# A float32 decoder layer on eight cores: cast halves placed by tables, one more unit in plain float32, and rstd by GpSimd's power

## The chip, the cores and the metric

The kernel runs on the 8 cores of one Trainium2 chip. Each core computes one of the eight sequences, without talking to the others. A time is the device time in microseconds (us) of the slowest core, and a kernel's time is the median of its runs.

A core has TensorE (PE in the profile: matmuls, PEld its weight loads), VectorE (DVE), ScalarE (ACT), GpSimd (POOL) and SyncE (SP), which here issues the DMAs. Each engine runs its own list of instructions strictly in the order in which it is written; between engines there are only semaphores.

## The reference

For one sequence of 128 rows and 512 columns (three residual blocks, each followed by a layer norm, all float32):

```python
# 1. linear attention with decay, 32 heads of 128
qkv  = silu(x @ qkv_w.T);  scores = (q k^T) * decay;  y = scores v
y    = norm_w * y * rsqrt(mean(y * y) + 1e-5)
x    = layernorm(x + (sigmoid(x @ gate_w.T) * y) @ out_w.T)
# 2. cross attention, 32 query heads on 8 key heads, rotary positions, mask
q, k, v = x @ Wq, ctx @ Wk, ctx @ Wv
x    = layernorm(x + softmax(mask(rope(q) rope(k)^T / sqrt(128))) v @ Wo)
# 3. gated FFN with integer weights, hidden width 1376
x    = layernorm(x + (silu(s1 * x @ w_gate.T) * (s2 * x @ w_up.T)) @ w_down.T * s3)

layernorm(x) = (x - mean(x)) / sqrt(var(x) + 1e-5)
```

The reference scans the first attention in blocks of 32 with a state; the kernel does the same sum for all 128 rows at once with one decay table per head.

## The kernel before, in words

**Units.** All weights are cut into units of 512 rows by 512 columns (1 MB, four chunks of 128 rows). `UNITS` is the list in the order of use: for each of the 8 groups of four heads ("q", g), ("k", g), ("v", g), ("gate", g), and between them ("out", g - 1); then ("kx", 0), ("out", 7), ("vx", 0), ("vx", 1); then ("qx", 0) to ("qx", 7) with ("kx", 1) and the ("outx", i) among them; at last the FFN's nine units. SyncE loads them in this order into a ring of 8 slots (`load_unit`, L371 to L382); the load of unit n waits until unit n - 8 is used up. The first four units come in pieces (`PIECES`).

**Casts.** A float32 product is made of three products in the faster type float32r: `w_hi` is the weight rounded by a ScalarE copy (`hi_of`, L420 to L429), `w_lo` what is left, subtracted by VectorE (`lo_of`, L663 to L672); TensorE adds `x_hi w_hi + x_hi w_lo + x_lo w_hi`, 12 matmuls for a unit. Both casts go by halves of a unit (two chunks), half number 2n and 2n + 1 for unit n. Units in `WHOLE` (nine of them, L110) are multiplied in plain float32 by 4 matmuls and need no cast; the trace has such a matmul as two records (`raw` in its operands).

**Order of the casts.** ScalarE and VectorE do the casts between their other work. In each place of their lists a call `ahead(name)` or `up_to(until)` casts all halves up to a number that is not yet done. Before, that number comes from formulas over the unit's number (`lo_until` and `hi_until`, L148 to L156), with steps in `LO_STEPS`, and in the cross attention from `LO_PLAN` and `HI_PLAN` (L141 to L145). So the halves stand in pairs, and in about the same place of each group.

**A head group of the first attention.** TensorE projects q, k, v and gate, turns (transposes) q and k in between, then scores, the output product of the group before, and `y_ps` = scores times v (`times_v`, L1151). ScalarE does silu, copies, `square` and the gate's tanh; VectorE copies `k_t`, makes `probs` (scores times decay, L835), `z` (`gate_y`), `y` (`scale_z`) and `y_lo` (`z_lo`). `z` waits for `square`, TensorE's turn of z waits for `z`.

**Cross attention.** VectorE rotates each ("qx", i) (`cosed`, `sined`, `rotated`, L842 to L867), caps the scores by the mask, takes the row maximum, and after ScalarE's exponentials scales the rows (`normalise`, L913); TensorE turns `rotated` and `pb`, makes scores and the product with v. The layer norm's 1/std of the rows is multiplied into the cosines of q (L889, L890), so the projections only wait for the centred x.

**rstd, four times** (rms norm and three layer norms). VectorE has the variance (`var_done`), ScalarE takes Sqrt of it plus epsilon (`sqrt_var`, L467), with its table loaded by hand ahead of it (L546, L614, L649) and another one after it; VectorE takes the reciprocal and one Newton step (`newton_step`, L719 to L724), and multiplies by `inv` and `newton` in one operation. In a layer norm x is centred first (`centre`, L749). The last one centres 512 columns at once and scales two halves, each of which goes out by its own DMA (L396 to L398).

**Second layer norm.** The last output unit is multiplied by halves of its columns into two banks (`by_columns`); VectorE adds them to x and takes statistics side by side (`add_sides`), and TensorE fills the time with `keep_clock` (2 matmuls of zeros) and turns the centred x (`turn_x`).

Of the kernel before, what the change touches and what calls it, by code (L numbers as in the profile page):

```python
# [26 lines left out]
P = 128  # L27
# [51 lines left out]
def _turns():  # L79
# [7 lines left out]
    for i in range(1, GROUPS + 2):  # L87
# [4 lines left out]
        if i == 4:  # L92
# [17 lines left out]
WHOLE = {UNIT[name] for name in (("q", 0), ("k", 0), ("out", GROUPS - 1), ("outx", 0), ("outx", 1), ("outx", 6),  # L110
                                   ("outx", GROUPS - 1), ("qx", 0), ("kx", 1))}
# [9 lines left out]

COLUMN_PARTS = {1: COLUMN_HALVES, 2: COLUMN_HALVES, 3: [slice(0, DIM)]}


def is_whole(name):
    return UNIT[name] in WHOLE
# [7 lines left out]
def wholes_before(kind, g):  # L134
# [6 lines left out]
LO_PLAN = [UNIT[name] for name in (("kx", 1), ("qx", 4), ("outx", 0), ("outx", 1), ("outx", 2), ("outx", 3),  # L141
                                   ("outx", 5), ("outx", 6))]
HI_PLAN = [UNIT[name] for name in (("qx", 4), ("outx", 0), ("outx", 1), ("outx", 2), ("outx", 3), ("outx", 5),
                                   ("outx", 6), ("outx", 7))]
LO_STEPS = [UNIT[name] for name in (("v", 1), ("gate", 1), ("v", 6), ("gate", 6), ("kx", 0), ("kx", 0))]  # L145


def lo_until(n):  # L148

    return 2 * (n + 2) + sum(n >= step for step in LO_STEPS)  # L150


def hi_until(n):

    more = 0 if n < UNIT["gate", 0] else 2 if n < UNIT["gate", 1] else 1 if n < UNIT["kx", 0] else 2
    return lo_until(n) + more  # L156
# [18 lines left out]
def build(nc, x_t, x_rows, ctx_t, pos, mask, weights, ffn_weights, ffn_scales, norm_w, decay, rope_table, consts, out):  # L175
# [191 lines left out]
    with nc.Block() as block:  # L367
# [49 lines left out]

        @block.scalar
        def _(act):
# [13 lines left out]
            def up_to(until):  # L433

                until = min(until, 2 * len(UNITS))
# [4 lines left out]
            def ahead(name, less=0):  # L440

                up_to(hi_until(UNIT[name]) - less)

            def silu(dst, name):
                wait_used(act, name)
                nc.scalar.activation(dst[:, :], bank_of(name)[:, :], ACT.Silu).then_inc(bank_free(name), 1)

            def copy_turned(dst, name):
                wait_turned(act, name)
# [3 lines left out]

# [960 lines left out]
```

## Time and profile before

| what | us |
| --- | --- |
| median of 3 runs (273.69 to 274.24) | 273.69 |
| the profiled execution | 272.59 |
| its span on the slowest core, 6 | 270.8 |
| spans of the eight cores | 265.8 to 270.8 |
| TensorE busy in the span | 255.5 (94%) |
| VectorE busy | 220.5 (81%) |
| ScalarE busy | 194.3 (72%) |
| GpSimd busy | 7.0 (3%) |
| casts `w_hi` on ScalarE, 120 | 118.4 |
| casts `w_lo` on VectorE, 120 | 138.9 |
| weights loaded | 72 MB |

The span is the time between the first and the last instruction of a core; the profiled execution took 1.8 us more than it. A timeline row gives start, duration, engine, line, operation, what it writes and reads, how many instructions are drawn together (x4), and in brackets the idle time before it with what ended it. Matmuls are pipelined, so a row's duration on PE can reach into the next row: the distance of two starts is the better measure. The chain of waits is the work that ended last, followed back from the end.

### The profile page before, as it was taken

What the parts mean: (1) busy time and instruction counts of PE and PEld (TensorE: products, weight loads), DVE (VectorE), ACT (ScalarE), POOL (GpSimd) and SP (SyncE); (2) the same over time, 40 slices, a digit from 0 to 9 for tenths busy, and PEclk for the clock granted to TensorE, in tenths of its full rate; (3) what the DMA queues carried; (4) which work ended last, traced back from release to release, by engine and by line L of the source; (5) the groups of instructions that cost most, each with busy time, mean ns of one, the idle gap of its engine ahead of it and who ended that gap; (6) DMA issues with size and microseconds to landing.
All of it is one profiled execution on the core that took longest, in us unless ns stands there. A gap on an engine that the chain in (4) does not pass through costs nothing.

```text
span 270.8 us, 3486 instructions; the slowest of 8 cores (265.8 to 270.8 us)
## 1 busy us (share of the span) xinstructions
PE 255.5 (94%) x1213; PEld 198.1 (73%) x1213; DVE 220.5 (81%) x300; ACT 194.3 (72%) x333; POOL 7.0 (3%) x12
## 2 busy tenths in 40 slices
PE   5789699999999999999999999989999999999991
PEld 3347588888888888888888766757677777668981
DVE  1125689898997969979997688999899995699955
ACT  1796878794977949779796667477897434879630
POOL 0000000001430000000000000000000000000000
PEclk9999799999999999999999999999999999999999
DMA  5999999999999999999999959977286866383001
GB/s 60 337 290 326 345 338 345 341 334 335 333 346 332 346 333 323 345 339 342 330 349 329 338 225 311 355 244 271 102 311 224 272 219 229 109 310 116 2 0 39
DMA packets 12577, 72.93 MB, mean 269 GB/s; under 512 B 1792, under 2 KB 2304, under 8 KB 4624
## 3 DMA queue, kind: packets, MB, share of 16 engines
q1 hardware_dynamic: 11952, 72.29, 79.4%
q10 hardware_dynamic: 576, 0.35, 0.8%
q8 instruction: 10, 0.16, 0.2%
q14 instruction: 7, 0.06, 0.1%
q0 software_dynamic: 32, 0.07, 0.1%
HBM read 72.44 MB, written 0.26 MB: 268 GB/s over the span
## 4 chain that ended last, share of the span: by engine, by line
PE 76%; DVE 9%; DMA 6%; ACT 3%; SPq 3%; issue 2%; DVEq 0%; ACTq 0%
PE proj L1037 44%; PE acc L1037 15%; PE turned_ps L1126 7%; DMA raw<-weights 6%; DVE w_lo L671 4%; PE y_ps L1160 3%; SPq L382 3%; PE scores_ps L1148 2%; ACT w_hi L429 2%; PE y_ps L1239 2%; PE scores_ps L1224 2%; DVE pb L916 1%; DVE neg_max L910 1%; DVE x_res L954 1%; ACT pb L578 1%
## 5 line engine op out<-in xcount | busy, mean ns | idle before, releaser
L671 DVE TENSOR_TENSOR w_lo<-raw,w_hi 128x1024 fp32r<-128x1024 f32 (+2 forms) x120 | 138.9, 1202 | 15.4 <-ACT w_hi L429 15.3
L429 ACT ACTIVATE w_hi<-raw 128x1024 fp32r<-128x1024 f32 (+2 forms) x120 | 118.4, 1041 | 4.8 <-DMA raw<-weights 3.7
L1037 PE MATMUL proj<-w_hi,x_hi 128*128 128x512 f32 (+1 forms) x172 | 73.4, 427 | 1.8 <-DVE w_lo L671 1.5
L1037 PE MATMUL proj<-w_lo,x_hi 128*128 128x512 f32 (+1 forms) x172 | 67.6, 393 | 0.0
L1037 PE MATMUL proj<-w_hi,x_lo 128*128 128x512 f32 (+1 forms) x172 | 53.2, 390 | 0.0
L1037 PEld LDWEIGHTS proj<-w_hi,x_hi 128*128 128x128 f32 x172 | 32.8, 191 | 9.1 <-issue 2.5
L1037 PEld LDWEIGHTS proj<-w_lo,x_hi 128*128 128x128 f32 x172 | 32.9, 191 | 6.7 <-issue 1.4
L1037 PEld LDWEIGHTS proj<-w_hi,x_lo 128*128 128x128 f32 x172 | 32.5, 189 | 7.2
L578 ACT ACTIVATE pb<-pb,neg_max 128x128 f32<-128x128 f32 x32 | 12.5, 392 | 10.1 <-DVE neg_max L910 10.1
L455 ACT ACTIVATE squares<-y_ps 128x512 f32<-128x512 f32 x8 | 4.8, 596 | 18.6 <-PE y_ps L1160 18.6
L1037 PE MATMUL proj<-raw,x_raw 128*128 128x512 f32 x24 | 13.4, 720 | 3.1 <-DMA x_raw<-x_t 3.1
L1037 PEld LDWEIGHTS proj<-raw,x_raw 128*128 128x128 f32 x24 | 5.5, 235 | 10.3 <-issue 5.9
L695 DVE SCALAR_TENSOR_TENSOR z<-gate,y_ps 128x512 f32<-128x512 f32 x8 | 5.5, 687 | 8.7 <-ACT squares L455 8.7
L1037 PE MATMUL acc<-w_hi,y_hi 128*128 128x512 f32 x28 | 11.5, 412 | 0.0
L1037 PE MATMUL acc<-raw,yx_full 128*128 128x512 f32 x24 | 11.1, 592 | 0.0
L1037 PE MATMUL acc<-w_lo,y_hi 128*128 128x512 f32 x28 | 10.9, 390 | 0.0
L1160 PE MATMUL y_ps<-v_sb,probs 128*128 128x128 f32 x64 | 8.5, 276 | 2.2 <-DVE probs L835 2.2
L1160 PEld LDWEIGHTS y_ps<-v_sb,probs 128*128 128x128 f32 x64 | 8.3, 191 | 2.9 <-DVE probs L835 2.4
L1224 PEld LDWEIGHTS scores_ps<-kx_t,qx_t 128*128 128x128 f32 x64 | 8.4, 191 | 1.0 <-issue 0.5
L450 ACT ACTIVATE qx_t<-turned_ps 128x512 f32<-128x512 f32 x8 | 4.7, 593 | 6.1 <-PE turned_ps L1126 6.0
L450 ACT ACTIVATE p_t<-turned_ps 128x512 f32<-128x512 f32 x8 | 4.7, 592 | 5.9 <-PE turned_ps L1126 5.9
L1148 PEld LDWEIGHTS scores_ps<-q_t,k_t 128*128 128x128 f32 x64 | 8.4, 191 | 0.6
(160 smaller groups left out, 363.5 us busy)
## 6 DMA issues: line engine op xcount, KB each, us to landing
raw<-weights SPq DMA_DIRECT2D x56, 1024.0 KB, 11.6
raw<-ffn_weights SPq DMA_DIRECT2D x6, 1024.0 KB, 5.4
raw<-weights SPq DMA_DIRECT2D x8, 256.0 KB, 8.0
raw<-weights SPq DMA_DIRECT2D x4, 512.0 KB, 12.5
raw<-ffn_weights SPq DMA_DIRECT2D x2, 704.0 KB, 4.1
raw<-ffn_weights SPq DMA_DIRECT2D x1, 768.0 KB, 4.2
x_raw<-x_t ACTq DMA_DIRECT2D x1, 256.0 KB, 7.5
ctx_raw<-ctx_t SPq DMA_DIRECT2D x1, 256.0 KB, 10.9
```

Source lines behind the costliest of these rows:

```text
L382: sp.dma_start(dst, src).then_inc(piece_in[n][j] if n in PIECES else raw_in[n % RING], 16)
L429: nc.scalar.activation(dst, src, ACT.Copy).then_inc(hi_done, 1)
L450: nc.scalar.activation(dst, turned_bank(name)[:, :, :], ACT.Copy).then_inc(turned_free(name), 1)
L578: last = nc.scalar.activation(pb[i % 2][:, h, :], pb[i % 2][:, h, :], ACT.Exp, bias=neg_max[i % 2][:, h:h + 1], accum_out=row_sum[i % 2][: ...
L671: nc.vector.tensor_tensor(slot_rows(w_lo, n, rows), src, slot_rows(w_hi, n, rows).bitcast(FP32), ALU.subtract).then_inc(lo_done, 1)
L695: nc.vector.scalar_tensor_tensor(out=z[:, :], in0=gate[:, :], scalar=1.0, in1=y_ps[:, :], op0=ALU.add, op1=ALU.mult).then_inc(gated, 1)
L1037: ins = nc.tensor.matmul(bank, left, right, start=(first and m == 0), stop=(last and m == len(high + low) - 1))
L1126: last = nc.tensor.transpose(turned_bank(name)[0:source.shape[-1], c, :], source, ident)
L1148: last = nc.tensor.matmul(scores_ps[:, h, :], k_t[:, h, :], q_t[:, h, :], start=True, stop=True)
L1160: last = nc.tensor.matmul(y_ps[:, cols], probs[:, h, :], v_sb[:, cols], start=True, stop=True)
L1224: last = nc.tensor.matmul(scores_ps[:, h, :], qx_t[:, h, :], kx_t[:, i, :], start=True, stop=True)
L1239: nc.tensor.matmul(y_ps[:, :], vx[:, i, :], p_t[:, :, :], start=True, stop=True).then_inc(y_done, 1)
```

## The change

It has three parts.

1. Two tables, `HI_AHEAD` for ScalarE and `LO_AHEAD` for VectorE, take the place of the formulas. A key names one operation of that engine, the value the number of halves that must be cast ahead of it. Every operation now has a call `ahead(key)` in front of it, inside the helpers; without a key in the table nothing is cast there.
2. ("v", 0) joins `WHOLE`: 4 matmuls in plain float32 and no casts, from `raw`, as its two pieces land.
3. `sqrt_var`, `newton_step`, `eps`, `std`, `newton`, `rms_inv` and three of the seven table loads on ScalarE are gone. VectorE computes `var_eps` ahead of the centring, GpSimd raises it to the power -0.5 (its list goes on with four of these, behind the rotary tables), and VectorE waits for `inv_done`. The last layer norm no longer centres by itself: subtraction and scale are one operation for each half of the columns.

The core of the diff:

```diff
-WHOLE = {UNIT[name] for name in (("q", 0), ("k", 0), ("out", GROUPS - 1), ("outx", 0), ("outx", 1), ("outx", 6),
-                                   ("outx", GROUPS - 1), ("qx", 0), ("kx", 1))}
+WHOLE = {UNIT[name] for name in (("q", 0), ("k", 0), ("out", 7), ("outx", 0), ("outx", 1), ("outx", 6), ("outx", 7), ("qx", 0), ("kx", 1), ("v", 0))}
...
+HI_AHEAD = {("v", 0): 8, ("gate", 0): 11, ("q", 1): 13, ("y_hi", 0): 15, ("k", 1): 16, ("v", 1): 17,
+            ("gate", 1): 19, ("square", 1): 22, ("q", 2): 23, ("y_hi", 1): 24, ("k", 2): 26, ("turned_q", 2): 27,
...
+            ("y_hi", 6): 76, ("k", 7): 77, ("v", 7): 78, ("gate", 7): 80, ("square", 7): 83, ("load_exp", 0): 86,
+            ("y_hi", 7): 90, ("x_hi", 1): 91, ("x_full", 1): 92, ("vx", 1): 96, ("exps", 0): 97,
+            ("turned_probs", 0): 98, ("exps", 1): 102, ("turned_probs", 1): 106, ("exps", 2): 107,
+            ("turned_probs", 2): 108, ("turned_probs", 3): 110, ("exps", 4): 111, ("exp1", 4): 112,
+            ("exps", 5): 114, ("yx_hi", 4): 115, ("exps", 6): 121, ("turned_probs", 6): 122, ("yx_hi", 7): 124,
+            ("load_silu", 0): 125, ("x_hi", 2): 127, ("f_gate", 0): 130, ("f_gate", 1): 134, ("f_gate", 2): 137,
+            ("mid_hi", 1): 138}
+
+LO_AHEAD = {("k_t", 0): 8, ("probs", 0): 9, ("z", 0): 11, ("norm_w", 0): 12, ("y_lo", 0): 16, ("probs", 1): 19,
+            ("z", 1): 22, ("y_lo", 1): 24, ("k_t", 2): 26, ("rows", 0): 28, ("z", 2): 30, ("y", 2): 34,
+            ("y_lo", 2): 35, ("k_t", 3): 37, ("probs", 3): 38, ("z", 3): 41, ("y", 3): 43, ("y_lo", 3): 44,
...
+            ("cap", 1): 72, ("y_lo", 6): 76, ("k_t", 7): 77, ("probs", 7): 79, ("z", 7): 83, ("y", 7): 84,
+            ("sined_kx", 0): 85, ("rotated_kx", 0): 86, ("rope_scale", 0): 89, ("x_lo", 1): 91, ("qx", 0): 92,
+            ("qx", 1): 95, ("normalise", 0): 97, ("normalise", 1): 101, ("normalise", 2): 105,
+            ("normalise", 3): 107, ("normalise", 4): 109, ("yx_lo", 3): 110, ("normalise", 5): 112,
+            ("yx_lo", 4): 113, ("normalise", 6): 114, ("capped", 7): 115, ("normalise", 7): 116, ("yx_lo", 6): 123,
+            ("side_outx", 0): 124, ("normed", 2): 127, ("mid", 1): 134, ("mid", 2): 135, ("mid_lo", 2): 137,
+            ("sum", 3): 138}
...
+            pool.wait_ge(power_set, 1)
+            for n in range(4):
+                pool.wait_ge(var_done, n + 1)
+                nc.gpsimd.tensor_tensor(inv[n][:, :], var_eps[:, :], power[:, :], ALU.pow).then_inc(inv_done, 1)
...
+            def ahead(name):
+
+                until = HI_AHEAD.get(name, 0)
                 for half in range(next_half[0], until):
                     hi_of(half // 2, half % 2)
                 next_half[0] = max(next_half[0], until)
...
             square(last_g)
-            act.preload_act_table(ACT.Sqrt)
-            sqrt_var(0, ms[:, :], 1.0 / (HEADS * P))
+            ahead(("load_exp", 0))
+            act.preload_act_table(ACT.Exp)
             z_hi(GROUPS - 1)
...
-            def newton_step(var):
-
-                link(nc.vector.reciprocal(inv[:, :], std[:, :]))
-                link(nc.vector.scalar_tensor_tensor(out=newton[:, :], in0=inv[:, :], scalar=var, in1=inv[:, :],
-                                                    op0=ALU.mult, op1=ALU.mult))
-                link(nc.vector.tensor_scalar(newton[:, :], newton[:, :], -0.5, 1.5, ALU.mult, ALU.add))
-
-            def times_inv(dst, src):
-                return nc.vector.tensor_scalar(dst, src, inv[:, :], newton[:, :], ALU.mult, ALU.mult)
+            def times_inv(n, dst, src):
+                return nc.vector.tensor_scalar(dst, src, inv[n][:, :], None, ALU.mult)
...
+                    link(nc.vector.bn_aggr(mean_var[:, :], stats[:, :, :]))
+                nc.vector.tensor_scalar(var_eps[:, :], mean_var[:, 1:2], LN_EPS, None, ALU.add).then_inc(var_done, 1)
+
+            def centre(n):
+
+                aggregate(n)
+                for cols in COLUMN_HALVES:
                     nc.vector.tensor_scalar(x_res[:, cols], x_res[:, cols], mean_var[:, 0:1], None, ALU.subtract)\
                         .then_inc(centred, 1)
-                link(nc.vector.tensor_scalar(var_eps[:, :], mean_var[:, 1:2], LN_EPS, None, ALU.add))
-                dve.wait_ge(std_done, n + 1)
-                newton_step(var_eps[:, :])
-                dve.wait_ge(centred, sum(len(COLUMN_PARTS[m]) for m in range(1, n + 1)))
+                dve.wait_ge(inv_done, n + 1)
+                dve.wait_ge(centred, 2 * n)
...
-            centre(3)
+            aggregate(3)
+            dve.wait_ge(inv_done, 4)
             for cols in COLUMN_HALVES:
-                times_inv(x_res[:, cols], x_res[:, cols]).then_inc(normed, 1)
+                nc.vector.tensor_scalar(x_res[:, cols], x_res[:, cols], mean_var[:, 0:1], inv[3][:, :],
+                                        ALU.subtract, ALU.mult).then_inc(normed, 1)
```

Between `bn_aggr` and `rope_scale` of the first layer norm the order on VectorE is now: `var_eps`, centring, the wait, halves 86 to 88 around the two cosine products and `x_lo`, then `normed`.

## Rows read from the trace of the kernel before

**Rows 1.** The view of the cores: span, mean granted TensorE clock.

```profile
core 2: 269.8 us, clock 0.983
...
core 6: 270.8 us, clock 0.992
```

**Rows 2.** Busy us PE, PEld, DVE, ACT, POOL by stretch, core 6; clock, DMA share, GB/s.

```profile
30.00:151.00 121.00, 121.00 (x627) 101.93 (x626) 107.07 (x121) 96.03 (x131) 6.59 (x7) 0.99 1.00 337
...
30.00:35.00 5.00, 5.00 (x20) 4.04 (x19) 3.05 (x4) 3.77 (x6) 0.00 (x0) 0.66 0.99 334
```

**Rows 3.** The waits of PE on core 6: us in total, times, longest.

```profile
PE y_ps L1160 <- DVE probs L835: 2.2, 1, 2.2
...
PE turned_ps L1126 <- DVE pb L916: 0.8, 1, 0.8
```

**Rows 4.** The chain of waits, core 6: start us, us, what.

```profile
30.86 4.35 PE proj L1037 x12
...
35.65 2.75 PE proj L1037 x12
...
48.43 0.89 PE y_ps L1160 x8
...
65.31 0.89 PE y_ps L1160 x8
...
155.47 3.43 PE acc L1037 x8
```

**Rows 5.** The timeline of core 6 at the start.

```profile
17.97 0.60 PE L1126 MATMUL turned_ps<-cst,q_sb 128*128 128x128 f32 x4
...
23.61 0.47 PE L1037 MATMUL proj<-w_hi,x_hi 128*128 128x512 f32 x1 [0.34 <-DVE w_lo L671]
...
26.45 1.05 PE L1148 MATMUL scores_ps<-q_t,k_t 128*128 128x128 f32 x8
...
25.59 2.01 ACT L429 ACTIVATE w_hi<-raw 128x1024 fp32r<-128x1024 f32 x2 [1.10 <-DMA raw<-weights]
28.70 2.00 ACT L429 ACTIVATE w_hi<-raw 128x1024 fp32r<-128x1024 f32 x2 [1.10 <-DMA raw<-weights]
...
26.69 2.36 DVE L671 TENSOR_TENSOR w_lo<-raw,w_hi 128x1024 fp32r<-128x1024 f32 x2 [1.30 <-ACT w_hi L429]
```

**Rows 6.** The timeline of core 2 in the same place.

```profile
27.16 2.36 DVE L671 TENSOR_TENSOR w_lo<-raw,w_hi 128x1024 fp32r<-128x1024 f32 x2 [0.85 <-ACT w_hi L429]
...
30.18 1.16 PE L1160 MATMUL y_ps<-v_sb,probs 128*128 128x128 f32 x8 [1.75 <-DVE probs L835]
```

**Rows 7.** The timeline of POOL, core 6.

```profile
0.24 0.10 POOL L1407 MEMSET const-float32-0.0<- 128x1 f32 x1 [0.24 <-issue]
...
71.06 1.18 POOL L413 TENSOR_SCALAR cos<-angles 128x64 f32<-128x64 f32 x1 [6.03 <-DMA angles<-rope_table,row_i]
72.31 1.73 POOL L415 TENSOR_SCALAR sin<-angles 128x64 f32<-128x64 f32 x2
```

**Rows 8.** The timeline of DVE at the end, core 6.

```profile
266.26 0.21 DVE L755 BATCH_NORM_AGGREGATE mean_var<-stats 128x2 f32<-128x12 f32 x1
...
267.73 0.73 DVE L727 TENSOR_SCALAR x_res<-x_res,inv,newton 128x256 f32<-128x256 f32 x2
```

**Rows 9.** The timeline of DVE around the first layer norm, core 6.

```profile
159.02 0.75 DVE L885 SCALAR_TENSOR_TENSOR x_res<-acc,rms_inv,x_res 128x512 f32<-128x512 f32 x1 [0.54 <-PE acc L1037]
...
167.40 0.69 DVE L854 TENSOR_TENSOR cosed<-proj,cos_q 128x512 f32<-128x512 f32 x1 [0.60 <-PE proj L1037]
```

**Rows 10.** The timeline of PE in the same place, core 6.

```profile
169.95 0.60 PE L1126 MATMUL turned_ps<-cst,rotated 128*128 128x128 f32 x4
```

**Rows 11.** The timeline of ACT in the cross attention, core 6.

```profile
194.80 0.58 ACT L450 ACTIVATE p_t<-turned_ps 128x512 f32<-128x512 f32 x1
```

**Rows 12.** The timeline of PE at the last head group, core 6.

```profile
228.23 0.79 PE L1037 MATMUL acc<-w_hi,yx_hi 128*128 128x512 f32 x1
```

**Rows 13.** The timeline of PE ahead of the FFN, core 6.

```profile
240.44 0.70 PE L1126 MATMUL turned_ps<-cst,x_res 128*128 128x128 f32 x4
```

More of the change, by code:

```diff
@@ L138 @@
 OUT_SPLITS = splits_before("out", GROUPS)
[L141 to L150, printed above, removed]
@@ L438, in up_to @@
                 next_half[0] = max(next_half[0], until)
-            def ahead(name, less=0):
-                up_to(hi_until(UNIT[name]) - less)
             def silu(dst, name):
+                ahead(name)
                 wait_used(act, name)
@@ L448, in copy_turned @@
             def copy_turned(dst, name):
+                ahead(("turned_" + name[0], name[1]))
                 wait_turned(act, name)
@@ L681, in up_to @@
                 next_half[0] = max(next_half[0], until)
-            def ahead(name, less=0):
-                up_to(lo_until(UNIT[name]) - less)
             def gate_y(g):
+                ahead(("z", g))
                 dve.wait_ge(squared, g + 1)
@@ L735, in add_sides @@
                 for side, cols in enumerate(COLUMN_HALVES):
+                    ahead(("side_" + last_unit[0], side))
                     if side == 0:
@@ L783, in rows_of_table @@
             def rows_of_table():
+                ahead(("rows", 0))
                 dve.wait_ge(pos_in, 16)
@@ L829, in _ @@
                                             ALU.subtract).then_inc(ctx_lo_done, 1)
+                ahead(("probs", g))
                 dve.wait_ge(scores_done, g + 1)
@@ L844, in rope_products @@
                 r = ROTATIONS.index(name)
+                ahead(name)
                 wait_used(dve, name)
@@ L862, in rope_products @@
                 between()
+                ahead(("rotated_" + name[0], name[1]))
                 wait_out_of_bank(dve, name)
@@ L908, in row_max @@
             def row_max(i):
+                ahead(("row_max", i))
                 dve.wait_ge(scores_capped, i + 1)
@@ L913, in normalise @@
             def normalise(i):
+                ahead(("normalise", i))
                 dve.wait_ge(exp_done, i + 1)
@@ L945, in _ @@
             row_max(last_g)
-            up_to(2 * FFN_START)
             normalise(last_g)
             yx_lo_of(last_g - 1)
-            ahead(("outx", rest + 1), 1)
             yx_lo_of(last_g)
-            ahead(("outx", rest + 1))
+            ahead(("sum", 2))
             wait_used(dve, ("outx", last_g - 1))
@@ L989, in _ @@
                     mid_lo_of(n - 1)
-                ahead(("f_up", n))
-            for n in range(F_PARTS):
-                ahead(("f_down", n))
             mid_lo_of(F_PARTS - 1)
+            ahead(("sum", 3))
             wait_used(dve, ("f_down", F_PARTS - 2))
```

124 lines of the change are left out of this document (55 added, 69 removed).

## The prediction

> **What bounds the kernel now.** I read the view of the cores first. The slowest core, 6, has a span of 270.8 us, core 2 has 269.8 [rows 1]. The profiled execution took 272.59 us, so 1.8 lie outside the span; the median of the runs is 273.69, 1.1 above that execution. My sum is made on the span and 1.8 + 1.1 = 2.9 are added at the end.
>
> Then the busy time by stage: from 30 to 151 us TensorE is busy 121.00 of 121.00 us [rows 2]. There TensorE is the bound, and an edit there saves nothing unless it takes work off TensorE. The waits of TensorE, 5 to 262 us, name where it starves: 2.2 us for `probs`, 0.8 for `pb` [rows 3]. The timeline shows how the first comes about: ScalarE casts ("q", 1) when it lands, at 25.59, released by the DMA, VectorE subtracts both halves from 26.69 on [rows 5], then comes `probs`, and only at 30.86 does the chain of waits have the matmuls of ("q", 1) [rows 4]. These 12 took 4.35 us where 12 others took 2.75. TensorE's mean granted clock was 0.66 from 30 to 35 us, so most of these matmuls ran at its lower level, 1.2 GHz, after TensorE had been idle for 2.2 us [rows 2, 3]; that cost 4.35 - 2.75 = 1.6 us. Core 2 idled 1.75 there, kept the higher level and reached `y_ps` at 30.18 [rows 6].
>
> So the places where this change can move the end are the start, single stalls from 160 to 241 us, and the last 5 us.
>
> **Start: the unit ("v", 0) whole.** Four float32 matmuls replace twelve of float32r. Eight records of such a unit take 3.43 us in the chain against 2.75 for twelve [rows 4], so TensorE has 0.7 us more work. In exchange ScalarE loses two casts of 1.06 and VectorE two subtractions of about 1.2 [rows 5]. TensorE need not wait for them: it can begin at 18.4, right after the turn of `q_sb` (17.97 [rows 5], and 0.44 for a turn, as between the first two rows of [rows 4]). 18.4 + 3.43 = 21.8, then a turn, then ("gate", 0). That one started at 23.61 and had waited 0.34 for `w_lo` [rows 5], whose half is cast when it lands; so all that ("v", 0) gives up to 23.5 is hidden by the DMA. Gain 0.1, in the 1.2 below. With weights that land earlier it could give 23.6 - 22.3 = 1.3.
>
> **Start: one half fewer ahead of `probs`.** Before, both halves of ("q", 1) stand ahead of `probs(0)`. The scores are done at 26.45 + 0.9 = 27.35, but VectorE subtracts from 26.69 for 2.36, to 29.05 [rows 5]. The new table says 9 at ("probs", 0): one half. Then `probs` runs 27.9 to 28.5, `y_ps` from 28.5, and ("q", 1) follows 1.2 behind at 29.7 rather than at 30.86. Gain 1.2. It is the same on core 2, where two subtractions of 2.36 start at 27.16 and `y_ps` at 30.18 [rows 6]. Is the next weight there? ("q", 1) was cast at 25.59 and ("k", 1) at 28.70, as they landed, so a unit comes each 3.1 us, and a group's five units take TensorE 16.9 (one group's `y_ps` at 48.43, the next one's at 65.31) or 3.4 each [rows 4, 5]. ("gate", 1) lands near 34.9, TensorE wants it near 39, and its cast and subtraction take 2.3. It holds, and the lead grows by 0.3 a unit. The table's order in each later group (ten subtractions of 1.2 and five other operations of 0.6 make 15 us in 16.9) leaves `z`, `k_t` and `probs` 0.6 us or more ahead of TensorE when I lay the new order out by hand on these durations. I cost it at nothing: TensorE has no gap there, so no gain either; if the cover fails, a late operation costs 0.6 to 1.2 per group.
>
> The idle gap of core 6 becomes 27.35 to 28.5, 1.2 us, below the 1.75 after which core 2 kept its clock. I expect the lower level to be gone there: core 6 gains 1.2 + 1.6, and the slowest core is then core 2's kind, 269.8 - 1.2 = 268.6.
>
> **The layer norms' scale by GpSimd.** It removes three loads of ScalarE's tables (1.28 each), four Sqrt and on VectorE three or four small operations each time. All of that is hidden except at the end. What it adds is the latency P of GpSimd's `pow` on 128x1. The trace before has no `pow`; the nearest rows are a MEMSET of 128x1 with 0.10 us, and TENSOR_SCALARs of 128x64 with 1.18 the first, and 1.73 for two [rows 7]. Bounds 0.1 and 1.2; I take 0.9, as half of 1.73, since it is arithmetic. End: before, the aggregate ends at 266.48 and the first scaled half starts at 267.73, 1.25 later [rows 8]. Now: `var_eps` 0.15 and its hop 0.04, 0.03 to GpSimd, P, 0.03 back = 0.25 + P. The gain is 1.0 - P: 0.1, between -0.2 and 0.9. The two halves cost the same, one fused operation each.
>
> First norm (rms): `var_eps` comes at 152.3, `inv[0]` is needed at 159.02 [rows 9]. These 6.7 us hide it. GpSimd's first TENSOR_SCALAR shows nothing extra in its own span, 1.18 beside 0.87 for each of two later ones [rows 7]. The Trainium skill says in "GPSIMD Engine Reference" (Instruction dispatch) that the first call of a freshly loaded kernel pays about 6 us on top; by that page, as an estimate, `inv[0]` would come near 159.2, which is 0.2 late and under the 0.4 that `x_res` has in hand ahead of its turn, so the end would stay where it is; this trace shows no such call of `pow`.
>
> **First layer norm.** VectorE gets `inv[1]` near 162.0 (the residual starts at 159.02 [rows 9], `var_eps` is there 1.9 later as the aggregate and one small operation follow, then P 0.9 and hops), about as before. But three halves now stand ahead of `normed` and one more ahead of the first rotation, where before two stood there: 162.0 + 1.2 + 0.5 + 2.35 + 0.8 + 0.5 + 1.2 = 168.5 for `cosed`, which began at 167.40 [rows 9]. `rotated` is then done at 170.4, and TensorE wants to turn it at 169.95 [rows 10]. Loss 0.5; it goes on through the scores to `pb` at 178.24, where TensorE waited 0.8 already [rows 3]. Between 0 (P = 0.1) and 1.0.
>
> **Middle.** At 194.80 `p_t` was late behind four casts, 0.3 on TensorE [rows 11]; the table puts one cast there: gain 0.3. The same pattern stands once more near 217.7, four subtractions ahead of a normalise, 0.2 late; now two stand there: gain 0.2. At the last head group the second half of ("outx", 5) now waits behind `capped(7)`, which starts at 226.15, and `row_max`; `w_lo` is ready near 228.8 (1.2 behind a `row_max` that ends at 227.6), and TensorE wants it at 228.23 [rows 12]: loss 0.5, of which 0.2 was lost at 230.24 anyway, so 0.3.
>
> **Second layer norm.** The first of the two halves ahead of the sum goes, so the last side is added right when it is there, 0.45 earlier; `var_eps` ahead of the centring takes 0.2 back. TensorE's filler ends near 240.2 and the turn started at 240.44 [rows 13]. Gain 0.2. The FFN was busy without a gap and has its halves in time.
>
> Sum over the common terms: +0.5 - 0.3 - 0.2 + 0.3 - 0.2 - 0.1 = 0.0. Span 268.6. Plus 2.9: **271.5 us**, 0.8% below 273.69.
>
> **The rivals.**
> 1. The clock stays low after a gap. There are now two gaps, 22.3 to 23.45 and 27.35 to 28.5, and core 2's kind could be caught as core 6 was. For: core 6. Against: both gaps are shorter than its 2.2 and core 2's 1.75. Then 1.6 comes back on the slowest core; the order's 1.2 remains, measured against a slowest core that had it too: 273.69 - 1.2 = 272.5.
> 2. GpSimd's `pow` is slow, slower than two of its first TENSOR_SCALARs, P = 2 x 1.18 = 2.4. Place: three waits on `inv_done`. End: 2.4 - 1.0 = 1.4, against my -0.1: +1.5. First layer norm: +1.5, because VectorE stands in the wait ahead of the cosines. Second: `inv[2]` at 242.4, `x_lo` 243.0, where TensorE's low products want it at 242.1: +0.9. 271.5 + 3.9 = 275.4, slower. It decides from P near 1.9 (two terms a us, a third from 1.4: 2 x 1.0 + 0.5 pays back my 2.2). Against it: no row of GpSimd for a short operation is above 1.2.
> 3. The tables bring as many stalls as they take. The new places put one `w_lo` between nearly all small operations; where VectorE is 88% busy (107.07 of 121, [rows 2]) one late `z` per group at 0.15 on average over eight groups, and the 0.5 of the first layer norm doubled, eat the 2.2: 273.7, no change. For: that share. Against: TensorE did not wait for either in 121 us.
>
> **How the numbers follow.** Forecast 50%, rival 1 20%, rival 2 14%, rival 3 16%. The likeliest time is 271.5. Range: below, P = 0.1 gives 0.8 at the end and 0.5 at the first norm, 270.2, and if the others' gaps cost something that I don't see another 1.0: 269.2. Above, it takes in rivals 1 and 3 and stops at 274.0. About 0.2%, 0.55 us, is what a measurement can tell from no change. Faster: the forecast nearly whole (0.48), rival 1 (0.18), a part of 3 (0.03): 0.69. The same: what is left of the forecast and of rival 1 (0.02 each) and 0.10 of rival 3: 0.14. Slower: rival 2 (0.14) and 0.03 of rival 3: 0.17.
>
> **What would show it.** TensorE's `y_ps(0)` at 28.5 on a core like 6, and its wait for `probs` near 1.2. ("v", 0) as eight records of `raw` from 18.4. Mean of the `inv` group on GpSimd near 0.9. `cosed` of ("qx", 0) at 168.5 less the start's gain, and TensorE idle 0.5 ahead of the turn. The stretch of 121 us again full. Wrong would be: GpSimd's row above 2 us; a wait of TensorE in the first stage; a granted clock under 0.9 behind the second gap on most cores.

## The result and the profile after

The changed kernel takes **271.09 us** (median of 5 runs, 270.23 to 271.82) where the one before takes 273.69. The ratio is 0.9905, with a 95% interval from 0.9882 to 0.9929: 2.6 us faster. The forecast was 271.5. That it came within 0.4 us is in part luck: one step and several terms were off, in opposite directions, as the cores show. Single executions of these programs can run some per cent longer, with a lower granted clock on one half of the chip; they are in none of the times and ratios here.

The view of the cores after, in the profiled execution (270.75 us outside, so 1.85 lie around the span, as before):

```profile
core 3: 267.3 us, clock 0.998
core 4: 268.9 us, clock 0.985
...
core 7: 268.0 us, clock 0.998
```

The slowest span went from 270.8 [rows 1] to 268.9. Two comparisons on every core say where the time came from. The first is the start, as the lag from the first `w_hi` cast of ("q", 1) to `y_ps(0)`: 4.11 us before on seven of the eight cores (4.33 on the other), 2.97 after on seven, and 4.06 on core 4. The second are fixed stretches behind the start. On every core all but the first lie within 0.06 us of the values shown; so does the first on five cores before and on all eight after, and the three others before have 120.32, 120.47 and 120.79:

```
stretch                                        before   after
turn of z(0) to product 7 (usual core)         120.23   120.23
product 7 to the filler before 2nd layer norm   83.18    82.82
filler to turn of x_res                          1.96     1.83
first FFN matmul to last aggregate              24.90    24.90
last aggregate to last scaling of x_res          1.47     1.06
```

Product 7 is the output product of the last head group, ("out", 7); the filler is `keep_clock`. The last column is shorter by 0.36 + 0.13 + 0.41 = 0.90 us in all. The forecast's sum for these common terms was 0.0.

The start on core 3 of the kernel after, TensorE first, then VectorE and ScalarE (start us, us, engine, line, operation, what ended the idle time ahead). It answers to [rows 5, 6]; its ("q", 1) is cast at 25.65, core 6's was at 25.59:

```profile
26.72 1.05 PE L1140 MATMUL scores_ps<-q_t,k_t 128*128 128x128 f32 x8
28.63 1.16 PE L1152 MATMUL y_ps<-v_sb,probs 128*128 128x128 f32 x8 [0.86 <-DVE probs L826]
...
26.75 1.23 DVE L663 TENSOR_TENSOR w_lo<-raw,w_hi 128x1024 fp32r<-128x1024 f32 x1 [1.13 <-ACT w_hi L437]
27.89 0.68 DVE L826 TENSOR_TENSOR probs<-scores_ps,decay_sb 128x512 f32<-128x512 f32 x1
28.49 1.21 DVE L663 TENSOR_TENSOR w_lo<-raw,w_hi 128x1024 fp32r<-128x1024 f32 x1
...
25.65 2.01 ACT L437 ACTIVATE w_hi<-raw 128x1024 fp32r<-128x1024 f32 x2 [1.41 <-DMA raw<-weights]
```

One subtraction stands ahead of `probs`, the other behind it, and `y_ps` starts 2.98 behind the cast. On core 4, the slowest, the timeline of TensorE is another:

```profile
17.95 3.67 PE L1029 MATMUL proj<-raw,x_raw 128*128 128x512 f32 x8
21.46 0.60 PE L1118 MATMUL turned_ps<-cst,k_sb 128*128 128x128 f32 x4
24.03 0.47 PE L1029 MATMUL proj<-w_hi,x_hi 128*128 128x512 f32 x1 [1.97 <-DVE w_lo L663]
...
25.50 0.61 PE L1029 MATMUL proj<-w_hi,x_hi 128*128 128x512 f32 x1
25.91 0.63 PE L1029 MATMUL proj<-w_lo,x_hi 128*128 128x512 f32 x1
...
28.04 1.48 PE L1140 MATMUL scores_ps<-q_t,k_t 128*128 128x128 f32 x8
30.30 1.16 PE L1152 MATMUL y_ps<-v_sb,probs 128*128 128x128 f32 x8 [0.78 <-DVE probs L826]
```

("v", 0) is the eight records of `raw`. Behind it TensorE waits 1.97 us for ("gate", 0); the second half of that unit has matmuls 0.42 us apart where the first has 0.23. They ran at the lower level, 1.2 GHz. The view by stretch shows the granted clock there, and TensorE's steady stretch beside [rows 2]:

```profile
30.00:151.00 121.00, 120.62 (x630) 101.52 (x630) 108.10 (x124) 97.25 (x132) 6.19 (x7) 1.00 1.00 337
23.00:28.00 5.00, 3.97 (x12) 3.20 (x13) 3.39 (x4) 3.20 (x4) 0.00 (x0) 0.75 0.98 316
```

The unit took 4.01 us instead of 2.85 and the scores 1.48 instead of 1.05; `y_ps(0)` came 4.06 behind the cast, where the other cores have 2.97. Of the 0.38 us that 30 to 151 lacks of its 121, 0.30 lie at its beginning, where the wait for `probs` ends at 30.30.

The powers on GpSimd, core 4, and VectorE around the last of them [rows 7, 8]:

```profile
151.41 1.50 POOL L424 TENSOR_TENSOR inv<-var_eps,power 128x1 f32<-128x1 f32 x1 [76.38 <-DVE var_eps L865]
159.97 0.59 POOL L424 TENSOR_TENSOR inv<-var_eps,power 128x1 f32<-128x1 f32 x1 [7.06 <-DVE var_eps L741]
238.73 0.59 POOL L424 TENSOR_TENSOR inv<-var_eps,power 128x1 f32<-128x1 f32 x1 [78.17 <-DVE var_eps L741]
265.29 0.55 POOL L424 TENSOR_TENSOR inv<-var_eps,power 128x1 f32<-128x1 f32 x1 [25.98 <-DVE var_eps L741]
...
151.10 0.15 DVE L865 TENSOR_SCALAR var_eps<-ms 128x1 f32<-128x1 f32 x1
...
264.82 0.21 DVE L740 BATCH_NORM_AGGREGATE mean_var<-stats 128x2 f32<-128x12 f32 x1
265.06 0.15 DVE L741 TENSOR_SCALAR var_eps<-mean_var 128x1 f32<-128x1 f32 x1
265.88 0.73 DVE L992 TENSOR_SCALAR x_res<-x_res,mean_var,inv 128x256 f32<-128x256 f32 x2 [0.67 <-POOL inv L424]
```

From the start of the aggregate to the scaling it is 1.06 where it was 1.47: P, the latency of the power, is 0.55 here. The first layer norm on VectorE, core 4 [rows 9]:

```profile
158.00 0.75 DVE L874 SCALAR_TENSOR_TENSOR x_res<-acc,inv,x_res 128x512 f32<-128x512 f32 x1 [0.71 <-issue]
...
160.59 1.23 DVE L663 TENSOR_TENSOR w_lo<-raw,w_hi 128x1024 fp32r<-128x1024 f32 x1 [0.18 <-POOL inv L424]
...
166.56 0.68 DVE L844 TENSOR_TENSOR cosed<-proj,cos_q 128x512 f32<-128x512 f32 x1
...
167.87 0.69 DVE L859 TENSOR_TENSOR rotated<-cosed,sined 128x512 f32<-128x512 f32 x1
```

From the residual to `cosed` it is 8.56 us, 8.38 before [rows 9], and TensorE's turn at 168.95 waited for nothing.

### The profile page after: what moved, and what is told of

Its sections match the earlier page's. It is cut to its first block, busy times and chain, and to the rows that moved or that the text cites. A ratio compares the mean times of both kernels' runs of the same rounds, so it can differ in the third digit from the quotient of the medians.

```text
span 268.9 us, 3452 instructions; the slowest of 8 cores (264.5 to 268.9 us)
## 1 busy us (share of the span) xinstructions
PE 254.9 (95%) x1209; PEld 196.8 (73%) x1209; DVE 215.8 (80%) x284; ACT 188.6 (70%) x324; POOL 9.8 (4%) x16
## 4 chain that ended last, share of the span: by engine, by line
PE 75%; issue 10%; DMA 5%; DVE 4%; SPq 3%; ACT 2%; POOLq 0%; POOL 0%; DVEq 0%
PE proj L1029 41%; PE acc L1029 16%; PE turned_ps L1118 7%; DMA raw<-weights 5%; PE scores_ps L1140 3%; PE y_ps L1152 3%; SPq L385 3%; PE scores_ps L1216 2%; PE y_ps L1231 2%; DVE w_lo L663 1%; PE y_ps L1081 1%; PE scores_ps L1081 1%; ACT pb L578 1%; DVE rotated L859 1%; DVE neg_max L902 0%
## 5 line engine op out<-in xcount | busy, mean ns | idle before, releaser
L663 DVE TENSOR_TENSOR w_lo<-raw,w_hi 128x1024 fp32r<-128x1024 f32 (+2 forms) x118 | 137.3, 1202 | 15.5 <-ACT w_hi L437 15.0
L1029 PE MATMUL proj<-w_hi,x_hi 128*128 128x512 f32 (+1 forms) x168 | 71.5, 426 | 2.2 <-DVE w_lo L663 2.0
L1029 PE MATMUL proj<-w_lo,x_hi 128*128 128x512 f32 (+1 forms) x168 | 65.7, 391 | 0.0
L1029 PE MATMUL proj<-w_hi,x_lo 128*128 128x512 f32 (+1 forms) x168 | 51.9, 391 | 0.0
L1029 PEld LDWEIGHTS proj<-w_hi,x_hi 128*128 128x128 f32 x168 | 31.8, 189 | 9.0 <-issue 4.1
L1029 PEld LDWEIGHTS proj<-w_hi,x_lo 128*128 128x128 f32 x168 | 31.7, 189 | 7.0
L1029 PEld LDWEIGHTS proj<-w_lo,x_hi 128*128 128x128 f32 x168 | 32.0, 190 | 6.4 <-issue 1.4
L1029 PE MATMUL proj<-raw,x_raw 128*128 128x512 f32 x32 | 16.1, 655 | 3.2 <-DMA x_raw<-x_t 3.2
L1029 PEld LDWEIGHTS proj<-raw,x_raw 128*128 128x128 f32 x32 | 6.6, 211 | 11.3 <-issue 6.5
L424 POOL TENSOR_TENSOR inv<-var_eps,power 128x1 f32<-128x1 f32 x4 | 3.2, 808 | 187.6 <-DVE var_eps L741 111.2
```

The costliest lines, as they stand in the source:

```text
L663: nc.vector.tensor_tensor(slot_rows(w_lo, n, rows), src, slot_rows(w_hi, n, rows).bitcast(FP32), ALU.subtract).then_inc(lo_done, 1)
L1029: ins = nc.tensor.matmul(bank, left, right, start=(first and m == 0), stop=(last and m == len(high + low) - 1))
```

## Experiments

All ratios are to the kernel before, run on the same chip, with a 95% interval; differences between two changed kernels are differences of such ratios. "Late" cores are the four whose first weights land some 3 us after the other four's (last section), and the lag is that from the first cast of ("q", 1) to `y_ps(0)`.

**The change once more, and the power alone.** `as_changed` is the changed kernel again. `pow_only` has the new inverses with the old cast order and ("v", 0) in halves; `pow_whole` adds ("v", 0) whole to it; `after_split` is the changed kernel with ("v", 0) in halves.

```diff
 pow_only, pow_whole:
-LO_AHEAD = {("k_t", 0): 8, ("probs", 0): 9, ("z", 0): 11, ...
+LO_AHEAD = {("k_t", 0): 8, ("probs", 0): 10, ("norm_w", 0): 12, ...   # the order of before, in this form
 pow_only, after_split:
-... ("kx", 1), ("v", 0))}
+... ("kx", 1))}
```

> The changed kernel once more, so that the parts are compared with it on the same chip. Both theories: 271.1, ratio 0.990 (0.988 to 0.993). The profile: aggregate to first scaled half 0.85 us at the end, TensorE's first `z` turn to the product with y 120.2, from there to the filler 82.8.

> rstd by GpSimd's power alone; the order of the casts and the split ("v", 0) as before. Theory A (the end alone gains by it, since everything else of it lies beside TensorE): 0.41 at the end, nothing between: 273.3, ratio 0.9985. Rival B (the freed ScalarE and VectorE also let the cross attention and the second layer norm run closer): 0.41 and another 0.4 in the stretch from the product with y to the FFN, 272.8, ratio 0.997 or less.

> As the kernel with power alone, and ("v", 0) whole; the order of the casts as before. Theory A (the slow cores wait for the weights of ("gate", 0), so TensorE's earlier end of ("v", 0) is only a longer idle gap there): same as power alone within 0.3 us on the cores whose weights come late, lag from the cast of ("q", 1) to `y_ps(0)` still 4.1; if the gap of about 2 us lowers TensorE's clock on one of them, 1.2 slower. Rival B (the whole unit is what brings the start forward): lag 3.0, 1.1 us faster than power alone, about 272.1.

> The changed kernel with ("v", 0) split as before (its two casts ahead of the silu of k, its subtractions ahead of the copy of k). Theory A: the lag from the cast of ("q", 1) to `y_ps(0)` stays at 3.0, the gap ahead of ("gate", 0) goes back to under 1 us on the late cores, and the time is the changed kernel's or up to 0.5 better: 270.6 to 271.1. Rival B (the whole unit brings the start): lag above 3.5, 272 or more.

Measured:

```
kernel        ratio    95% interval       lag, late cores   product 7 to filler   aggregate to scaling
as_changed    0.9899   0.9860 to 0.9939   2.97 to 4.67      82.82                 1.06
pow_only      0.9982   0.9958 to 1.0005   4.11              83.18                 1.06
pow_whole     0.9982   0.9961 to 1.0002   4.11              83.19                 1.06
after_split   0.9906   0.9874 to 0.9938   3.02 to 3.80      82.92                 1.06
```

(The 4.67 is one core whose ("gate", 0) took 4.09 us at the lower clock; that core set the time.) The power alone gives the 0.41 at the end and nothing else that shows (the turn of `x_res` even comes 0.06 later). ("v", 0) whole gives nothing in the old order, where the DMA hides it as the prediction said. In the new order the ratios do not tell it from halves either, but the traces do on single cores. The lag of `after_split` was expected to stay at 3.0 and is 3.78 and 3.80 on two of its four late cores. Core 4, its slowest, shows why:

```profile
21.70 0.75 PE L1029 MATMUL proj<-w_hi,x_hi 128*128 128x512 f32 x1 [2.02 <-DVE w_lo L663]
22.25 0.63 PE L1029 MATMUL proj<-w_lo,x_hi 128*128 128x512 f32 x1
...
20.00:25.00 5.00, 3.30 (x8) 2.63 (x9) 3.10 (x3) 3.93 (x6) 0.00 (x0) 0.68 1.00 315
```

With halves TensorE waits 2.02 us for the subtraction of ("v", 0), and the unit then runs partly at the lower level: 4.44 us to the turn of `k_sb`. So the whole unit takes away a gap, and falls behind it, that the prediction did not look at. Over all profiles the clock fell in ("v", 0) on 5 of 24 cores where the unit is in halves and on none of 88 where it is whole. What is left for most of the gain is the order of the casts.

**The order without the power.** `sqrt_back` is the changed kernel with Sqrt on ScalarE and the Newton steps on VectorE, as before.

```diff
+            act.preload_act_table(ACT.Sqrt)
+            sqrt_var(0, ms[:, :], 1.0 / (HEADS * P))
             ahead(("load_exp", 0))
-            act.preload_act_table(ACT.Exp)
```

> The changed kernel with rstd as before (Sqrt on ScalarE, reciprocal and Newton step on VectorE); tables and the whole ("v", 0) stay. Theory A: it loses the 0.41 of the end and nothing else: 0.4 above the changed kernel, 271.3, ratio 0.9915; aggregate to first scaled half 1.25 again. Rival B (the new order needs the free time that the power leaves on VectorE and ScalarE around the two layer norms): the cosines and the first rotation come late, TensorE waits 0.3 or more ahead of the turn of `rotated`, 271.8 or more.

It took 1.0001 of before (0.9975 to 1.0026): without the power the tables give nothing. The start was as in the changed kernel (a lag of 2.97 on all four late cores), but product 7 to the filler took 84.94 us, 2.1 more, and the stretch ahead of it 120.67. ScalarE, core 1 of this kernel, and then VectorE:

```profile
149.18 1.28 ACT L552 ACT_TABLE_LOAD   x1
150.48 0.30 ACT L478 ACTIVATE std<-ms,eps 128x1 f32<-128x1 f32 x1
150.68 5.02 ACT L436 ACTIVATE w_hi<-raw 128x1024 fp32r<-128x1024 f32 x5
...
151.75 1.23 DVE L676 TENSOR_TENSOR w_lo<-raw,w_hi 128x1024 fp32r<-128x1024 f32 x1 [1.61 <-ACT w_hi L436]
152.90 0.68 DVE L709 TENSOR_TENSOR y<-turned_ps,nw 128x512 f32<-128x512 f32 x1
153.50 0.15 DVE L725 RECIPROCAL inv<-std 128x1 f32<-128x1 f32 x1
```

and TensorE behind them:

```profile
153.63 3.70 PE L1047 MATMUL acc<-raw,y 128*128 128x512 f32 x8 [0.29 <-DVE y L709]
158.53 0.66 PE L1136 MATMUL turned_ps<-cst,rotated 128*128 128x128 f32 x4 [1.20 <-DVE rotated L877]
```

The new table leaves a cast to the place behind the last square. With the table load and `std` ahead of it, `w_lo` starts 1.61 late, and `y`, the Newton steps and `rotated` queue behind it on VectorE. Is this the loss, or are the Newton steps? `sqrt_moved` puts one cast ahead of the load, and nothing else:

```diff
+            ahead(("load_sqrt", 0))          # ("load_sqrt", 0): 84 in HI_AHEAD
             act.preload_act_table(ACT.Sqrt)
             sqrt_var(0, ms[:, :], 1.0 / (HEADS * P))
```

> The version with the new tables and the old Sqrt and Newton steps, with one edit: one w_hi cast is put ahead of the load of the Sqrt table behind the last square, where that version had all of them behind the load and the standard deviation (its w_lo cast there idled 1.61 us for a w_hi cast, and product 7, the turned rotated of kx(0) and everything behind them came later). Theory A (what that version lost is one queue position: the table load of 1.28 us and std of 0.30 stand ahead of the casts that the new table leaves to the place behind the last square): the idle of 1.61 goes, the stretch from the first turned z to product 7 falls from 120.67 to 120.23, the stretch from product 7 to the filler ahead of the second layer norm from 84.94 to about 83.5, and the time against the kernel before is 1.000 - 1.8/273.7 = about 0.9935. Theory B (the Newton steps on VectorE and the table loads themselves are what the new order has no room for): both stretches stay within 0.3 of 120.67 and 84.94 and the ratio at 1.000.

Ratio 0.9964 (0.9944 to 0.9984). The first stretch is 120.22 again on five cores, the second 83.79, and the idle time is gone:

```profile
149.56 1.05 ACT L436 ACTIVATE w_hi<-raw 128x1024 fp32r<-128x1024 f32 x1
150.62 1.28 ACT L553 ACT_TABLE_LOAD   x1
...
150.64 1.23 DVE L677 TENSOR_TENSOR w_lo<-raw,w_hi 128x1024 fp32r<-128x1024 f32 x1
151.78 0.68 DVE L710 TENSOR_TENSOR y<-turned_ps,nw 128x512 f32<-128x512 f32 x1
```

So 0.45 + 1.15 = 1.6 us of `sqrt_back`'s loss was one queue position. The expectation had 83.5 and a ratio of 0.9935; the interval lies just above that. About 1 us between product 7 and the filler remains over the changed kernel's 82.82. Of it 0.89 is there at the turn of the rotated ("qx", 0), which waits 0.37 us for VectorE's `rotated`. That fits the Newton steps on VectorE, in an order that was made without them, but no run takes them out by themselves. Both theories hold a part.

**The start's order.** `start_old` is the changed kernel with the first unit's casts as before.

```diff
-HI_AHEAD = {("v", 0): 8, ("gate", 0): 11, ...
+HI_AHEAD = {("v", 0): 8, ("gate", 0): 12, ...
-LO_AHEAD = {("k_t", 0): 8, ("probs", 0): 9, ("z", 0): 11, ("norm_w", 0): 12, ...
+LO_AHEAD = {("k_t", 0): 8, ("probs", 0): 10, ("norm_w", 0): 12, ...
```

> The changed kernel with the first unit's casts as in the old order: two w_lo halves of q(1) ahead of the first decay product (probs of group 0) instead of one, and both w_hi halves of k(1) ahead of the tanh of gate 0. Theory A (the start's gain is this one half): on the four cores whose weights come late, the lag from the first w_hi cast of q(1) to y_ps(0) is 4.1 again where the changed kernel has 3.0, everything behind is as in the changed kernel (stretches 120.2 and 82.8, end 1.06), and the time is 1.1 above that kernel's: ratio 0.9899 + 0.004 = about 0.994. Theory B (the start's gain is noise of where the weights land, or of the clock): the lag or the ratio does not move, 0.990.

Ratio 0.9980 (0.9969 to 0.9992), 2.2 us above `as_changed` and twice what was expected (by the two intervals, about 1 to 3.4). The lag is 4.11 on all eight cores, and from product 7 on the stretches are the changed kernel's. The rest is, by the trace, the clock: on five cores it is 5.2 to 5.4 us from `y_ps(0)` to the turn of z(0), with ("q", 1) between them, instead of 3.76. Core 2, TensorE, then its granted clock from 30.5 to 36 us:

```profile
30.64 1.85 PE L1152 MATMUL y_ps<-v_sb,probs 128*128 128x128 f32 x8 [2.77 <-DVE probs L826]
32.14 0.77 PE L1029 MATMUL proj<-w_hi,x_hi 128*128 128x512 f32 x1
32.71 0.63 PE L1029 MATMUL proj<-w_lo,x_hi 128*128 128x512 f32 x1
...
30.50:36.00 5.50, 5.36 (x20) 4.56 (x21) 2.84 (x4) 2.94 (x5) 0.00 (x0) 0.69 1.01 338
```

Counted over all profiles: in the order of before ("q", 1) ran at the lower level on 12 of 32 cores (one of eight in the profile before, three, three and five in `pow_only`, `pow_whole`, `start_old`); in the new order, without fillers, on none of 56. In each of the four profiles with the old start the slowest core was one of the 12.

**Fillers in the two gaps.** `fill_gate` puts one float32 matmul of 128x512 that nobody reads between the turn of `k_sb(0)` and ("gate", 0); `fill_both` one more ahead of ("v", 0)'s use in `y_ps(0)`.

```diff
+                if g == 0:
+                    keep_clock(1, squares)
```

> The changed kernel with one float32 matmul of zeros (128x512, 0.86 us) between the first turn of `k_sb` and ("gate", 0). On cores whose weights come late it lies in a wait of 1.2 to 2.3 us. Theory A (a wait of more than 2 us there lowers the clock on some core of most executions, and that core then is the slowest): no core has ("gate", 0) above 3.0 us; the lag from the cast of ("q", 1) to `y_ps(0)` is 2.97 on all late cores, and the median is 0.3 to 0.8 lower than the changed kernel's, 270.2. Rival B (the clock falls whatever stands in the gap, or the falls do not decide the slowest core): the same time within 0.2.

> As the one with a filler ahead of ("gate", 0), and a second one of the same size ahead of the first product of scores and v, where TensorE waits 1.0 to 1.9 us for `probs`. Theory A: in the order after the change that wait lowers no clock (none in 16 cores), so it adds nothing: the same as with one filler, or up to 0.2 more where the wait is under 0.86. Rival B: falls of the clock there count too, another 0.3 less.

Ratios 0.9877 (0.9845 to 0.9909) and 0.9870 (0.9838 to 0.9901). The gate's unit still took 4.19 us on core 3 of the first, but not by the clock, which was full there. TensorE waited inside the unit, for the subtraction of its second half:

```profile
26.03 0.50 PE L1029 MATMUL proj<-w_hi,x_hi 128*128 128x512 f32 x1 [0.92 <-DVE w_lo L663]
...
23.00:28.00 5.00, 4.08 (x19) 2.83 (x18) 2.77 (x4) 3.38 (x4) 0.00 (x0) 1.00 0.96 334
```

On the 24 cores of the three kernels with a filler the granted clock never fell between 16 and 260 us. Without one it fell at the gate's unit on 2 of 64, so this alone does not show that the filler holds it.

**One late half.** In the softmax tail the changed order puts the second half of ("outx", 5) behind `capped(7)`, which the prediction charged 0.3. `half_earlier` takes it ahead.

```diff
-("normalise", 6): 114, ("capped", 7): 115,
+("normalise", 6): 115, ("capped", 7): 116,
```

> The changed kernel with one subtraction more ahead of normalise(6) and ahead of capped(7) (115 and 116 for 114 and 115), so that the second half of ("outx", 5) is ready before TensorE wants it. VectorE idles 1.17 us ahead of normalise(6) after the change. Theory A (the 0.2 to 0.6 that TensorE waits there is hidden by the softmax of the last group anyway): the distance from the product with y to the filler stays at 82.8, no change. Rival B (it is on the path): 82.6 or less, 0.2 faster.

Ratio 0.9896 (0.9862 to 0.9930); product 7 to the filler 82.81 against 82.82. The half costs nothing: TensorE's stall of about 0.6 us there comes back ahead of the last turn, which waits for the softmax of group 7 anyway. (The slowest core of this profile, 4, lost its time elsewhere: 121.83 us from the turn of z(0) to product 7, with waits of 0.48 for `q_t` and 0.36 for `z`. The edit lies behind that stretch.) All three edits together:

> The changed kernel with three edits together: one float32 filler product of 128x512 between the turn of k(0) and gate 0, one ahead of y_ps(0), and half 115's w_lo cast of the softmax tail one operation earlier (which alone gave 0.9896 against 0.9899 of the changed kernel). Theory A (the fillers take the first 0.7 to 1.2 us of the stall that the clock can fall in, and the earlier half is hidden): ratio as with the two fillers alone, 0.987, with no core at the low clock in q(1). Theory B (the fillers' gain was chance): 0.990, the changed kernel's own. An effect of the earlier half would show as the stretch from product 7 to the filler ahead of the second layer norm below 82.8.

`combined` gave 0.9889 (0.9875 to 0.9902), no better than the fillers alone and, by the intervals, not better than the changed kernel. Its two stretches are 120.2 on six cores (120.31 and 120.80 on the others) and 82.82. Whether the fillers gain 0.1 to 0.3% or nothing stays open.

**A slower power.** `slow_power` puts two idle powers, each waited for, ahead of each real one.

```diff
+                for _ in range(2):
+                    nc.gpsimd.tensor_tensor(idle[:, :], var_eps[:, :], power[:, :], ALU.pow).then_inc(idle_done, 1)
+                    idles[0] += 1
+                    pool.wait_ge(idle_done, idles[0])
```

> The changed kernel with two idle powers of one element per partition on GpSimd ahead of each of the four real ones, each waited for, so that each inverse comes later by a latency D that the profile gives (1.2 to 1.8 us by the 0.59 us of one). Theory A (the prediction's rule: the first layer norm, the second and the end each pay the power's latency, 2.6 us of time per us of latency): +3.1 to +4.7 us over the changed kernel, ratio 1.001 to 1.007. Theory B (only the end pays it whole, since the 0.18 us that VectorE now idles ahead of each of the other two is followed by slack on TensorE's side): +D alone, ratio 0.994 to 0.9965. The rms norm's power is behind slack of several us in either.

Ratio 1.0002 (0.9984 to 1.0020), 2.8 us above `as_changed`. GpSimd and VectorE at the end, core 3:

```profile
268.44 1.18 POOL L428 TENSOR_TENSOR idle<-var_eps,power 128x1 f32<-128x1 f32 x2 [25.13 <-DVE var_eps L748]
269.70 0.55 POOL L431 TENSOR_TENSOR inv<-var_eps,power 128x1 f32<-128x1 f32 x1
...
268.21 0.15 DVE L748 TENSOR_SCALAR var_eps<-mean_var 128x1 f32<-128x1 f32 x1
270.28 0.73 DVE L999 TENSOR_SCALAR x_res<-x_res,mean_var,inv 128x256 f32<-128x256 f32 x2 [1.92 <-POOL inv L431]
```

`var_eps` to the scaling is 2.07, in the kernel after 0.82, so D = 1.25. It is paid whole at the end (1.06 to 2.31), 1.0 of it in the first layer norm (82.82 to 83.82) and 0.4 in the second (first FFN matmul to last aggregate 24.90 to 25.30). The sum is 2.65, or 2.1 us of time per us of latency: the first theory in its kind, its 2.6 too high. The ratio agrees: 2.65 us over 0.9899 would be 0.9996. TensorE's timeline in the first layer norm shows the wait:

```profile
171.58 0.66 PE L1125 MATMUL turned_ps<-cst,rotated 128*128 128x128 f32 x4 [0.76 <-DVE rotated L866]
```

## Why the prediction came out as it did

- **The bound.** Right. TensorE full over the 121 us, and every gain of the change lies ahead of it or behind.
- **("v", 0) whole.** Right as far as the old order shows it: hidden by the DMA, and `pow_whole` against `pow_only` shows no difference. In the new order it also keeps the clock from falling in ("v", 0), on cores like the two of `after_split`; the prediction had no term for that. What the text had as 0.34 ahead of ("gate", 0) became 1.97 of idle on core 4, since TensorE is there sooner; it expected 1.15 (22.3 to 23.45).
- **One half fewer ahead of `probs`.** Right, on the late cores of the profile after but one: 1.14 of lag against 1.2 predicted, `y_ps(0)` at 28.63 against 28.5, idle 0.86.
- **The clock.** Half right. At ("q", 1) the lower level is gone, as forecast, and `start_old` brings it back with the order alone. Rival 1, a new place for the fall in the gap ahead of ("gate", 0), happened too, on core 4, which then set the time: 1.1. The step that failed is "both gaps are shorter": 1.97 us of waiting isn't shorter than 1.75. In both profiles of the changed kernel the slowest core is one with this fall (core 0 of `as_changed` idled 2.11 us and had a lag of 4.67). It is rare: by the granted clock it happened on these 2 of the 64 cores without a filler where ("v", 0) is whole, and on none of the 24 where it is in halves, where the clock fell one unit earlier instead. Nine more of the 64 have a gate's unit of 3.5 to 3.8 us, but at the full clock, with a wait of 0.4 to 0.6 us inside it for the second half. So "a new place for the fall" is right in kind, and no count here shows that the whole unit makes falls more frequent.
- **P.** Mis-sized: 0.58 (0.59, 0.59, 0.55) where 0.9 was taken, as half of two TENSOR_SCALARs of 128x64. The end gained 0.41, not 0.1. The first call takes 1.50 us, 0.9 more, hidden in the 6.7 us ahead of the residual. It started 0.16 us behind the end of `var_eps` (151.25 and 151.41), so nothing unseen stands ahead of it either. The Trainium skill states in "GPSIMD Engine Reference" (Instruction dispatch) about 6 us on top for the first call of a freshly loaded kernel. This case's trace shows no such 6 us at the first `pow`, and the estimate of a near miss by that page did not come about.
- **First layer norm, loss 0.5.** Wrong. Product 7 to the turn of the rotated ("qx", 0) is 14.65 us after (core 1 of `as_changed`) and 14.64 before (core 6): no loss. From the residual to `cosed` the prediction has 9.5 us (159.02 to 168.5), measured are 8.56. Of this 0.9, 0.6 is in the sum 1.2 + 0.5 + 2.35 + 0.8 + 0.5 + 1.2 = 6.55 from `inv[1]` to `cosed`: measured 160.59 to 166.56 is 5.97, because records of one engine overlap by 0.06 to 0.1 at each of their starts (`w_lo` of 1.23 is followed 1.15 later). The other 0.3 is P. `slow_power` shows that the path is real and only had room: 0.25 of 1.25 passed unpaid. The step that failed here is the path by added durations.
- **Middle, -0.3 - 0.2 + 0.3.** The stretch gained 0.36 where 0.2 was summed, by other pieces. The stall of `p_t` at 194.80 went, but 0.06 was all that stayed, as TensorE then waited for `qx_t(4)`; the one near 217.7 gave 0.3; the half of ("outx", 5) cost nothing (`half_earlier`).
- **Second layer norm, 0.2.** 0.13.
- **Rival 2.** It didn't occur, but its rule was tried. It set the turning point at P = 1.9 and a slope of 2.6 (3.9 us of time for 1.5 of latency); `slow_power` has P = 0.58 + 1.25 = 1.8 and is level with before at 1.0002, by a slope of 2.1.
- **Rival 3** (stalls of the tables in the 121 us): none on the 16 cores of the two profiles of the changed kernel. In other profiles single cores lose time there, with the new order (`half_earlier`, core 4, 1.6 us) as with the old (before, core 3, 0.6).

The sum again, from the measured pieces: the slowest core before with a full clock at ("q", 1), core 2, has 269.8. Less 0.90 (the common pieces), less 0.09 (core 2 had 120.32 in the first stretch, core 4 has 120.23), less 0.05 (all of the start's gain that core 4 has left, a lag of 4.06 for 4.11, as its gate's unit was slow), plus 0.18 (its weights were cast at 26.24, core 2's at 26.06): 268.9, as measured. The forecast of 268.6 had 1.0 too little gain behind the start, and in it 1.15 too much gain and 0.18 too early weights. These cancel to 0.3, and that is luck. The 2.9 us added at the end turned out as 1.85 around the span and 0.34 from this execution to the median, 2.2; that makes 271.1.

Over many executions the change is worth 1.14 + 0.90 = 2.0 by the order and the norms. The rest of the 2.6 was not measured by itself. It fits the fall at ("q", 1), which cost 1.5 to 1.6 us on the slowest core of each profile with the old start and no longer comes, less the rarer fall at the gate's unit. That the order keeps the clock up at ("q", 1) is shown; why one gap brings it down and another doesn't is not.

What was not foreseen at all is that **the new order and the power are one change**. The prediction priced them apart: 1.2 for the order, 0.1 for the power. Apart they gave 0.2% (`pow_only`, 0.9982) and nothing (`sqrt_back`, 1.0001) or, with one cast placed for it, 0.4% (`sqrt_moved`, 0.9964); together 0.95%. The order leaves casts where a ScalarE with a Sqrt table to load has no time for them. Another order could give Sqrt more: `sqrt_moved` moved one cast only.

## What to carry to other kernels

When an order of work is written by hand for an engine, an operation of a table load's size put ahead of it in its queue costs what waits behind it: read which cast the next engine waits for, and place that one first. Durations of back-to-back records must not be added for a path; take the distance between their starts from a row with the same neighbours. Ahead of a first dense stretch, count the gaps on all cores and over several profiles: the four profiles with the old start show the clock's fall on one, three, three and five of eight cores. And read the granted clock before a long unit is called slow, since a wait inside it makes it as long.

## What the hardware showed beside

- **One core of each pair gets its first weights some 3 us later** (1.3 to 5.3 us over all 14 profiles). In the profile before it is cores 1, 2, 5 and 6, after it 1, 3, 4 and 7: always one of 0/1, 2/3, 4/5 and 6/7, and which one changes. Cores 4 and 5 after, 0 to 30 us (the last number is GB/s):

```profile
0.00:30.00 30.00, 22.65 (x60) 12.97 (x60) 6.34 (x10) 16.43 (x44) 0.42 (x5) 0.89 0.90 260
...
0.00:30.00 30.00, 24.43 (x80) 14.66 (x80) 9.44 (x13) 18.78 (x48) 0.42 (x5) 0.94 0.92 298
```

  This sets the kernel's time: the spans of the early cores are 264.5 to 265.3, of the late ones 267.3 to 268.9. No edit here changed it.
- **The idle time alone does not tell the clock.** In the order of before ("q", 1) kept the higher level behind idle gaps of 2.43 us (core 5 before) and 2.42 (core 1 of `pow_whole`) ahead of `y_ps(0)`, and lost it behind 1.87 (core 7 of `pow_only`) and 2.06 (core 0 of `pow_whole`).
